# The last 256 tokens of a fused attention and FFN kernel: second FFN matmul bank by bank, spikes by quarter

### Which function is being tuned?

```python
xn = layernorm(x)                         # x: (8, 4096, 1024)
# recurrent attention, 8 heads of 64, with decay gamma = sigmoid(decay_log)
q, k, v = phi(xn @ W_Q.T), phi(xn @ W_K.T), xn @ W_V.T
S = gamma * S + outer(k_t, v_t);  z = gamma * z + k_t        # for each token
y = (S.T q_t) / (z . q_t + eps) * sigmoid(xn @ W_g_w.T + W_g_b)
s = y @ W_O.T                             # 512 -> 1024
# spiking FFN
h = square(relu(xn @ W_fc.T))             # 1024 -> 4096
f = h @ W_proj.T                          # 4096 -> 1024
for _ in range(5):                        # membrane, threshold 1, decay 0.9
    reset = (mem - 1 > 0);  mem = 0.9 * mem + f - reset;  n += (mem - 1 > 0)
g = silu(n / 5)
out = x + s * g
```

### Which lines change?

In the last stage, the last 8 feature pairs keep their features (`HL` holds four of them in the idle input tile of the stage before). Their first-layer matmuls come first, and then banks 0 to 3 are finished one after the other, each followed by its output projection, which goes to banks 6, 7, 4 and 5. Each quarter (chunk, half) has its own eviction, five threshold compares into separate tiles `SG` (ten tiles, two sets of five), five identity matmuls that sum them into the quarter's own bank, tanh, gate, product, addition of `x` and store. The last quarter's addition is on VectorE instead of GpSimd.

```diff
+    lastp = (nst - 1) % 2
+    a_hl = [XR2[1 - lastp].base, XR2[1 - lastp].base + 8 * TT * 2]
+    HL = [sb(f"HL{i}", FH, BF16, a_hl) for i in range(4)]
+    a_sg = [YS[1 - lastp][0].base, YS[1 - lastp][0].base + ST * D * 4]
+    a_s2 = [AC[0].base, AC[0].base + D * 2]
+    SG = [sb(f"SG{i}", FH, BF16, a_sg if i < 8 else a_s2) for i in range(10)]
...
+        nk = min(8, np_) if s == nst - 1 else 0
+
+        def hbuf(j):
+            k = j - (np_ - nk)
+            return HL[k - 4] if k >= 4 else H2[j % 4]
...
-        def pjs(j):
-            h2 = H2[j % 4]
+        def pjs(j, units=tuple((t, d) for t in range(ST) for d in range(2))):
+            h2 = hbuf(j)
             for i in range(2):
                 ft = 2 * j + i
                 mms([(bank[t * 2 + d][:], h2[:, i * TT + t * CH:i * TT + (t + 1) * CH],
                       pj[:, ft * D + d * FH:ft * D + (d + 1) * FH], ft == 0, ft == NFT - 1,
-                      None) for t in range(ST) for d in range(2)],
...
-        for j in range(np_):
+                      None) for t, d in units],
...
+        def wos(t, d, b):
+            mms([(bank[b][:], yb[:, ft * TT + t * CH:ft * TT + (t + 1) * CH],
+                  wo[:, ft * D + d * FH:ft * D + (d + 1) * FH], ft == 0, ft == 3, None)
+                 for ft in range(4)], [yb.at(), wo.at()], [bankr(b)], [FH] * 4)
+
+        for j in range(np_ - nk):
             fcs(j)
             pjs(j)
+        if nk:
+            for j in range(np_ - nk, np_):
+                fcs(j)
+            for t in range(ST):
+                dma("SP", XO[t][:], x_d[s * ST + t], f"xo{(s * ST + t) % 2}",
+                    [dreg("x", s * ST + t)], [XO[t].at()], P * D * 4)
+            for u in range(2 * ST):
+                t, d = u // 2, u % 2
+                for j in range(np_ - nk, np_):
+                    pjs(j, ((t, d),))
+                wos(t, d, (6, 7, 4, 5)[u])
+            for u in range(2 * ST):
+                t, d = u // 2, u % 2
+                c = s * ST + t
+                lo, hi, wb = d * FH, (d + 1) * FH, (6, 7, 4, 5)[u]
+                ys, tg, gg, xo, ot = YS[s % 2][t], TG[t], GG[t], XO[t], OT[t]
+                act(t_act(FH), ys[:, lo:hi], bank[u][:], AF.Copy, [bankr(u)], [ys.at(lo, hi)])
+                sg = [SG[(u % 2) * 5 + k] for k in range(5)]
+                for k in range(5):
+                    vop(t_dve_sb(FH, 2), lambda e, k=k, ys=ys, sg=sg, lo=lo, hi=hi:
+                        e.tensor_scalar(out=sg[k][:], in0=ys[:, lo:hi], scalar1=THS[k],
+                                        scalar2=1.0, op0=ALU.is_gt, op1=ALU.mult),
+                        [ys.at(lo, hi)], [sg[k].at()])
+                for k in range(5):
+                    mms([(bank[u][:], identb[:], sg[k][:], k == 0, k == 4, None)],
+                        [sg[k].at(), identb.at()], [bankr(u)], [FH])
+                act(t_act(FH), tg[:, lo:hi], bank[u][:], AF.Tanh, [bankr(u)], [tg.at(lo, hi)],
+                    scale=0.1)
+                vop(t_dve_psum(FH), lambda e, u=u, tg=tg, gg=gg, lo=lo, hi=hi:
+                    e.scalar_tensor_tensor(out=gg[:, lo:hi], in0=tg[:, lo:hi], scalar=1.0,
+                                           in1=bank[u][:], op0=ALU.add, op1=ALU.mult),
+                    [tg.at(lo, hi), bankr(u)], [gg.at(lo, hi)])
+                vop(t_dve_psum(FH), lambda e, wb=wb, ot=ot, gg=gg, lo=lo, hi=hi:
+                    e.scalar_tensor_tensor(out=ot[:, lo:hi], in0=bank[wb][:], scalar=0.1,
+                                           in1=gg[:, lo:hi], op0=ALU.mult, op1=ALU.mult),
+                    [bankr(wb), gg.at(lo, hi)], [ot.at(lo, hi)])
...
+                if u < 2 * ST - 1:
+                    gop(t_pool(FH), add, *regs)
+                else:
+                    vop(t_dve_sb(FH), add, *regs)
+                dma("SP", out_d[c][:, lo:hi], ot[:, lo:hi], f"out{c % 2}", [ot.at(lo, hi)],
+                    [("Dout", 2 * c + d, 2 * c + d + 1, 0, P)], P * FH * 4)
+            return
```

More of the change, by code:

```diff
@@ L687, in fcs @@
                     [fc.at(ft * 8 * P, (ft + 1) * 8 * P), xr.at()], [bankr(b)], [TT] * 8)
-            rl, h2 = RL[j % 2], H2[j % 4]
+            rl, h2 = RL[j % 2], hbuf(j)
             act(t_act(FH), rl[:], bank[b][:], AF.Relu, [bankr(b)], [rl.at()])
@@ L699, in pjs @@
                       pj[:, ft * D + d * FH:ft * D + (d + 1) * FH], ft == 0, ft == NFT - 1,
-                      None) for t in range(ST) for d in range(2)],
-                    [h2.at(), pj.at(ft * D, (ft + 1) * D)], [bankr(k) for k in range(4)],
-                    [FH] * 4)
-        for j in range(np_):
+                      None) for t, d in units],
+                    [h2.at(), pj.at(ft * D, (ft + 1) * D)],
+                    [bankr(t * 2 + d) for t, d in units], [FH] * len(units))
@@ L705, in ffn, with add @@
+        def wos(t, d, b):
[3 more added lines that the diff above has]
+        for j in range(np_ - nk):
             fcs(j)
             pjs(j)
+        if nk:
[34 more added lines that the diff above has]
+                    [bankr(wb), gg.at(lo, hi)], [ot.at(lo, hi)])
+                def add(e, ot=ot, xo=xo, lo=lo, hi=hi):
+                    return e.tensor_tensor(out=ot[:, lo:hi], in0=ot[:, lo:hi],
+                                           in1=xo[:, lo:hi], op=ALU.add)
+                regs = [ot.at(lo, hi), xo.at(lo, hi)], [ot.at(lo, hi)]
+                if u < 2 * ST - 1:
[5 more added lines that the diff above has]
+            return
@@ L731, in ffn @@
                 b = 6 + d
-                mms([(bank[b][:], yb[:, ft * TT + t * CH:ft * TT + (t + 1) * CH],
-                      wo[:, ft * D + d * FH:ft * D + (d + 1) * FH], ft == 0, ft == 3, None)
-                     for ft in range(4)], [yb.at(), wo.at()], [bankr(b)], [FH] * 4)
+                wos(t, d, b)
                 lo, hi = d * FH, (d + 1) * FH
@@ L742, in ffn @@
                     [ot.at(lo, hi), xo.at()], [ot.at(lo, hi)])
-            dma("SP", out_d[c], ot[:], f"out{c % 2}", [ot.at()], [dreg("out", c)], P * D * 4)
+            dma("SP", out_d[c], ot[:], f"out{c % 2}", [ot.at()], [("Dout", 2 * c, 2 * c + 2, 0, P)], P * D * 4)
         late["n"] = 0
```

### Where does the old version spend its time?

How to read it: one execution, slowest core, us unless ns; L and a number is a source line. 1 busy time by engine, 2 the same in 40 slices (tenths; PEclk the granted TensorE clock), 3 DMA queues, 4 the chain that set the end, 5 groups by cost and what they waited for, 6 DMA issues and landing times.

```text
span 1365.5 us, 22336 instructions; the slowest of 8 cores (1360.6 to 1365.5 us)
## 1 busy us (share of the span) xinstructions
PE 1264.1 (93%) x9474; PEld 869.3 (64%) x9474; DVE 667.6 (49%) x1101; ACT 399.7 (29%) x698; POOL 254.5 (19%) x303
## 2 busy tenths in 40 slices
PE   0767999999989999999999999999999999999993
PEld 0556677777766666666666666666666666666661
DVE  0245576667652626345362644626264462635535
ACT  2543566656321212122121222222222221212211
POOL 2633454344210101010110101101010110101011
PEclk9988999999999999999999999999999999999997
DMA  9999632222340112020111101021010201201010
GB/s 157 208 194 215 156 103 92 94 93 86 78 124 1 37 65 70 16 70 16 70 55 48 70 16 70 16 70 69 32 70 16 70 31 71 70 17 70 1 62 31
DMA packets 30054, 99.09 MB, mean 73 GB/s; under 512 B 4099, under 2 KB 4100, under 8 KB 29956
## 3 DMA queue, kind: packets, MB, share of 16 engines
q1 hardware_dynamic: 23908, 75.64, 15.9%
q0 software_dynamic: 6048, 22.02, 10.3%
HBM read 90.31 MB, written 29.36 MB: 88 GB/s over the span
## 4 chain that ended last, share of the span: by engine, by line
PE 85%; DMA 6%; DVE 4%; ACT 2%; POOL 1%; issue 1%; SPq 0%; POOLq 0%; DVEq 0%
PE pb L360 84%; DMA XB<-x_tok 6%; PE pb L367 1%; ACT XN L377 1%; DVE AC L723 1%; DVE YB L589 1%; DVE QF L479 1%; DVE K L527 1%; DVE AT L541 1%; POOL XN L431 1%; ACT E L377 0%; SPq L390 0%; DVE SBD L583 0%; POOL stats L428 0%; POOL QG L515 0%
## 5 line engine op out<-in xcount | busy, mean ns | idle before, releaser
L360 PE MATMUL pb<-XRF,fc_sb 128*128 128x256 bf16 x4096 | 527.5, 273 | 0.0
L360 PE MATMUL pb<-pj_sb,H 128*128 128x512 bf16 x2048 | 525.4, 379 | 0.6
L360 PEld LDWEIGHTS pb<-XRF,fc_sb 128*128 128x128 bf16 x4096 | 401.3, 98 | 149.3
L690 DVE TENSOR_TENSOR H<-RL,pb 128x512 bf16<-128x512 bf16 x256 | 175.3, 685 | 421.0 <-ACT RL L377 421.0
L377 ACT ACTIVATE RL<-pb 128x512 bf16<-128x512 f32 x256 | 152.9, 597 | 640.4 <-PE pb L360 640.4
L360 PEld LDWEIGHTS pb<-pj_sb,H 128*128 128x128 bf16 x2048 | 199.4, 98 | 146.1 <-issue 3.9
L740 POOL TENSOR_TENSOR OT<-OT,XO 128x512 f32<-128x512 f32 x64 | 93.6, 1483 | 875.7 <-DVE OT L737 875.7
L723 DVE SCALAR_TENSOR_TENSOR AC<-YS,AC 128x1024 bf16<-128x1024 f32 x128 | 170.3, 1346 | 0.0
L360 PE MATMUL pb<-XR,wk_sb 128*128 128x256 bf16 x512 | 68.5, 283 | 13.3 <-DVE DN L559 7.7
L360 PE MATMUL pb<-wo_sb,YBF 128*128 128x512 bf16 x256 | 64.6, 387 | 14.7 <-DVE OT L737 14.7
L360 PE MATMUL pb<-XR,wq_sb 128*128 128x256 bf16 x512 | 69.4, 285 | 1.6 <-DVE XR L440 1.0
(11 more groups left out here) (71 smaller groups left out, 869.2 us busy)
## 6 DMA issues: line engine op xcount, KB each, us to landing
XB<-x_tok SPq DMA_DIRECT2D x32, 512.0 KB, 4.3
XO<-x_tok SPq DMA_DIRECT2D x32, 512.0 KB, 4.9
out<-OT SPq DMA_DIRECT2D x32, 512.0 KB, 3.2
fc_sb<-fc POOLq DMA_DIRECT2D x16, 512.0 KB, 27.2
xr_s<-XR SPq DMA_DIRECT2D x16, 512.0 KB, 3.5
pj_sb<-pj POOLq DMA_DIRECT2D x16, 512.0 KB, 63.3
XRF<-xr_s SPq DMA_DIRECT2D x16, 512.0 KB, 3.2
yb_s<-YB SPq DMA_DIRECT2D x16, 256.0 KB, 2.1
```

Source lines behind the costliest of these rows:

```text
L360: last = e.matmul(o, l, rh, start=st, stop=sp, tile_position=tp)
L690: vop(t_dve_psum(FH), lambda e: e.tensor_tensor(out=h2[:], in0=rl[:], in1=bank[b][:], op=ALU.mult), [rl.at(), bankr(b)], [h2.at()])
```

### What were the times without the change?

| | |
|---|---|
| time, median of 3 runs | 1368.79 us |
| profiled execution, its own time | 1367.02 us |
| its span, slowest core | 1365.5 us |
| TensorE matmul, busy | 1264.1 us (93%) |
| VectorE, busy | 667.6 us (49%) |
| ScalarE, busy | 399.7 us (29%) |
| GpSimd, busy | 254.5 us (19%) |
| granted TensorE clock, eight cores | 0.980 to 0.984 |

### What was expected?

TensorE was taken to bound the kernel until 1342.7 us, then VectorE's work to 1353.7 and a 3.7 us store end the span near 1357.4, 8.1 us earlier; from the 1368.8 median, 1360.7 us, range 1357.5 to 1363.8.

### Did it help?

About level: a run takes 0.45% less time than it did.

The changed kernel took 1361.5 us (median of 5 runs, 1360.6 to 1362.8) beside 1367.9 us for the kernel before; the ratio is 0.9955, with an interval of 0.9939 to 0.9971. The profiled execution took 1362.3 us, with a span of 1360.7 us on its slowest core.

The account below looks back on a forecast made before the run.

Parts of the forecast that it names:

- its chain of the old tail: After TensorE's last work at 1340.93 us: evictions, two compares 1.28 us, eight compare-adds 9.08, tanh, gate, product, add to 1361.23.
- TensorE would not stall: Last stage: first-layer groups run at 1.74 us a feature pair without stalling, then each bank takes 4.3 us of matmuls.
- the way to a slower kernel: First-layer run or bank-by-bank stretch stalls TensorE or runs at lower clock; half clock costs 17 us, 1378 us; little weight.
- The placer's order: End of last stage: the placer puts all spike sums behind the other TensorE work, which ends at 1342.7 us.
- the compares of the third bank: Compares of bank 2 wait for spike tiles freed by bank 0's sum; VectorE starts from 1343.0 us, they take 1.8 us.
- VectorE's stretch: From 1343.0 us: bank 2 compares 1.8 us, three gates and products 4.0, bank 3 compares 1.8, reaching 1350.6 us.
- The size of a compare itself: On VectorE in the last stage, a 512-wide compare should cost about 0.35 us.
- The end: After the last compare at 1350.6 us: one spike matmul 0.3 us, tanh 0.7, gate, product and add 2.1, to 1353.7.
- the last store: After the last add at 1353.7 us: half as large, 3.7 us, so the span ends near 1357.4 us.

### Why was the prediction right, and by how much its terms were off?

The prediction said 1360.7 us, in a range of 1357.5 to 1363.8; 1361.5 us was measured. It forecast that the end would come 8.1 us earlier. Times from VectorE's copies of the stage before to the end of the span, which are steady between cores to a few tenths of a us, show 6.2 us: 82.9 us in the kernel before, 76.7 us in the changed one.

**The main cause.** The vector work of the last 256 tokens used to lie wholly behind the last second-layer matmul, 20.3 us from there to the end of the last addition. Two things together bring that to 11.1 us: banks that fill at different times, and work in pieces of a quarter that can start on each. Neither does it alone, and a third, smaller part is said below. The lengths of the last stage, counted from the copies of the stage before (later "of the stage" is counted so too):

| matmul order | tail | stage us | gain |
|---|---|---|---|
| all banks at once | by chunk, counted on VectorE (before) | 82.9 | |
| all banks at once | by quarter, summed on TensorE | 80.4 | 2.5 |
| banks staggered | by chunk, counted on VectorE | 80.5 | 2.4 |
| banks staggered | by quarter, summed on TensorE (the change) | 76.7 | 6.2 |
| banks staggered | by quarter, counted on VectorE | 76.0 | 6.9 |
| banks staggered | the change, without three GpSimd additions | 75.0 | 7.9 |

Staggering the banks is worth 3.7 us where the work is by quarters (80.4 to 76.7). With banks staggered, cutting the chunk into quarters, with the count still on VectorE, gives 4.5 us (80.5 to 76.0). The last addition moves to VectorE with it, which is worth some 0.6 us of that by the rows (from the end of the last product to the end of the addition 0.72 us instead of 1.34), and the stores are split.

**A third part of the gain was not measured by itself.** All rows of the table but the first also have the output projection in four banks instead of two. In the kernel before, VectorE waited 1.45 and 0.99 us at the end for projection matmuls, which waited for their banks and then took 0.44 us each at a granted clock of 0.53. The prediction did not see this: its chain of the old tail goes from gate to product and addition, without the projection. An estimate from these rows: 2.4 us of waits go, and the projection matmuls moved ahead push the last second-layer matmul back by 0.9 us (old order) to 1.7 us (staggered), so four banks alone would be worth 0.7 to 1.5 us. That would be a good part of the 2.5 and 2.4 us in the second and third row; no run isolates it.

Summing the spikes on TensorE gives nothing on top: it costs 0.7 us. It does make VectorE's count shorter (1.77 us for five compares, against 3.33 us for a compare and four compare-adds). But the sums wait behind second-layer matmuls, and gates and free spike tiles wait for the sums: the first gate comes at 61.4 us of the stage and not at 54.5, and the last compare at 68.8 us, as late as the last compare-add without sums (68.9). Then tanh has to wait 0.85 us for the last two sum matmuls, where without sums it follows after 0.03 us. That is the 0.7 us.

**That TensorE would not stall was right.** The prediction had the first-layer groups run on without a gap, and the banks filled at 0.217 us a matmul. In the stretch from 1320 to 1340 us the changed kernel kept TensorE busy for 19.89 of 20.00 us at a granted clock of 1.00, its higher level, 2.4 GHz. So what it named as the way to a slower kernel, a TensorE that stalls or runs at the lower clock in the bank-by-bank stretch, did not come. Changed kernel, stretches (us, TensorE busy, weight loads, VectorE, ScalarE, GpSimd, then granted clock, share and GB/s of the DMA engines):

```profile
1320.00:1340.00 20.00, 19.89 (x125) 12.19 (x126) 6.98 (x15) 4.18 (x7) 0.00 (x0) 1.00 0.00 1
1351.00:1353.70 2.70, 1.51 (x3) 0.30 (x3) 1.80 (x3) 0.04 (x1) 1.18 (x1) 0.56 0.49 184
```

**The placer's order was wrong in a detail.** The prediction had the spike sums of the first two banks behind all other matmuls. In the trace six of them alternate one for one with the last bank's. The scheduler gives the end of a matmul operation 0.15 us more than its length:

```python
pick.end = t + pick.dur + (0.15 if e == "PE" else 0.0)
```

and two matmul operations into one bank depend on each other, so in its model the next of a bank is never ready in time, and something later in the program fills the place. For this program the scheduler gives the six alternating sums of the trace with this 0.15, and with 0.0 in its place it puts all sums behind the last bank; no run on the chip has that order. The last second-layer matmul ended at 61.3 us of the stage, not 60.1; with the banks staggered but without spike sums it ended at 60.05 us. In return the first sums freed their tiles earlier: the compares of the third bank began at 59.0 us, and 60.4 was predicted. That gave back 1.4 us.

**VectorE's stretch was under-sized.** From those compares to the last compare of the fourth bank the prediction had 7.6 us (1343.0 to 1350.6), and it took 9.8 (1342.98 to 1352.80). The missing term is contention with GpSimd, 1.8 of the 2.2 us: three compares took 2.85 us beside two additions, and 1.09 us with the additions left out, which made the stage 1.7 us shorter. The other 0.4 us is in the third bank's compares, which took 2.15 us for five and not 1.77, one for each sum that freed a tile between two matmuls of the last bank. The size of a compare itself was right (0.35 us predicted, 1.77 us for five). By the Trainium skill, page "SBUF — State Buffer", section "Who interferes with whom", a VectorE instruction in a two-port mode, which a `tensor_scalar` can be, and one with two SBUF inputs contend with GpSimd for a shared port pair. The traces agree: compares (1.49 us instead of 0.43) and compare-adds with two SBUF inputs (2.35 us instead of 1.28 for a pair) were stretched, and two gates that read one input from PSUM, beside an addition that began at 1347.10, took 1.34 us, as much as in the kernel without the additions.

**The end was under-sized too.** Between the last compare and tanh it had 0.4 us (one spike matmul 0.3, the start of tanh 0.1), and it took 0.85 us. The last two sum matmuls occupied 1.01 us. The granted clock was 0.56 from 1351.0 to 1353.7 us and 0.50 from 1352.6 on, the lower of its two levels, 1.2 GHz. Before that TensorE had no matmul for 3.3 us, then one, and then none for 0.9 us. For the last store 3.7 us was taken, because it is half as large, and it took 4.3. That is 0.5 and 0.6 us.

The sum: 1.4 us better, 2.2, 0.5 and 0.6 us worse make 1.9 us, the difference between 74.8 us predicted and 76.7 us measured. The mechanism was right: the overlap came, TensorE did not stall, and the chain at the end had the order that was forecast. That the time was right to 0.8 us is in part luck. The gain was over-forecast, 8.1 us against 6.2 us of the stage and 6.4 us of the median times; one error of 1.4 us went the other way, and the kernel before took 1367.9 us beside the changed one, 0.9 us less than the 1368.8 that the prediction started from.

### What carries over to other kernels?

At the end of a kernel, where no matmuls are left to hide vector work, stagger when accumulators get full and cut the work behind them into pieces that fit the steps; do both, since here, with the output projection in four banks each time, one without the other gave 2.4 to 2.5 us and the pair 6.2. Look also for short matmuls in the tail that wait for a bank: here VectorE waited 2.4 us for them. Before moving an addition to another engine, look at whether the engine that it leaves is what ends last, and at what the moved work waits for: the sums on TensorE saved VectorE 1.6 us a quarter, which it then spent waiting, and cost 0.7 us at the end. Measure a change to one stage from a mark in the trace just before it: whole times of 8 cores could not show a difference of 2.5 us that the mark gave to 0.1.

### What did the runs show of the hardware that was not expected?

- A GpSimd addition in SBUF stretched VectorE's compares and compare-adds beside it by 0.9 to 1.1 us, most of the addition's own 1.3 to 1.6 us. It left gates with a PSUM input as they are (1.34 us for two), and two products of which it overlapped the last 0.5 us (1.28 us with and without additions).
- Splitting the last store did not shorten the time behind the last addition. The last store of 256 KB landed 2.0 us after its issue and the one of 512 KB 2.6 us, but from the last addition to the end of the span it was 4.3 us both times. What fills the rest is not settled by these traces.
- Compare-adds that depend on each other took 5.00 us for four of 1024 wide; in the kernel before, with the chains of two chunks alternating, eight took 9.08 us. Four in one chain thus take 0.46 us more than half of eight in two.
